# Linear attention: the last head statistics of a quad go behind the next quad's rotations on VectorE, ScalarE and GpSimd

## The edit

The diff reorders calls within `stage_h` of three engines; no operation is added, removed or altered. On ScalarE (first hunk) the square of the old quad's pair 1 goes to the front, the second square of the new quad's first pair follows the first, and the root of the old pair goes behind the fourth square. On VectorE (second hunk) three rotations come first, then the norm sum of the first pair, the old pair's variance, the fourth rotation, the norms, and the old pair's reciprocal. On GpSimd (third hunk) the multiplication of the old pair goes behind all four sums of the rotation.

```diff
@@ ScalarE
                 def stage_h(i, first=False, last=False):
+                    if not first:
+                        square_outputs(i - 1, 1)
                     v_out(i, 0)
                     square(i, 0)
-                    if not first:
-                        square_outputs(i - 1, 1)
-                        deviation(i - 1, 1)
                     square(i, 1)
                     keys_turned(i, 0)
                     queries_turned(i, 0)
                     roots(i, 0)
+                    square(i, 2)
                     v_out(i, 1)
-                    square(i, 2)
                     if not first:
                         outputs_turned(i - 1, 0, 1)
                     square(i, 3)
+                    if not first:
+                        deviation(i - 1, 1)
                     keys_turned(i, 1)
                     roots(i, 1)
@@ VectorE
                 def stage_h(i, first=False, last=False):
 
-                    rope(i, 0)
+                    for c in range(3):
+                        rope(i, c)
+                    squares_summed(i, 0)
                     if not first:
                         variance(i - 1, 1)
-                    rope(i, 1)
+                    rope(i, 3)
+                    norms(i, 0)
                     if not first:
                         deviation(i - 1, 1)
-                    rope(i, 2)
-                    squares_summed(i, 0)
-                    rope(i, 3)
-                    norms(i, 0)
                     squares_summed(i, 1)
                     settle(dH, b * NQ + i, "ss1")
                     masked(i, 0)
@@ GpSimd
                     rotated(i, 0)
                     rotated(i, 1)
+                    rotated(i, 2)
+                    rotated(i, 3)
                     if not first:
                         normal(i - 1, 1)
-                    rotated(i, 2)
-                    rotated(i, 3)
                     value_weights(i, 0)
```

## What the kernel has to compute

```python
q = q * cos + _rotate_half(q) * sin
k = k * cos + _rotate_half(k) * sin
q = q / jnp.maximum(jnp.linalg.norm(q, axis=-1, keepdims=True), eps)
k = k / jnp.maximum(jnp.linalg.norm(k, axis=-1, keepdims=True), eps)
...
out = jnp.einsum('blhd,blhde->blhe', q, M)
mu = jnp.mean(out, axis=-1, keepdims=True)
var = jnp.mean(jnp.square(out - mu), axis=-1, keepdims=True)
out = (out - mu) / jnp.sqrt(var + 1e-05)
return out.reshape(B, L, D) @ Wo.T
```

## The kernel as it stood

| what | value |
|---|---|
| time, median of 3 runs | 5421.66 us (5419.1 to 5459.97) |
| time of the profiled execution | 5429.9 us |
| span of the profiled execution | 5428.1 us |
| TensorE busy, of the span | 4669.1 us (86%) |
| VectorE / ScalarE / GpSimd busy | 2848.7 / 1823.7 / 1544.2 us |
| start of one quad, 1167 to 1182 us: TensorE busy, granted clock | 13.25 of 15.00 us, 1.00 |
| rest of that quad, 1182 to 1208 us: TensorE busy, granted clock | 25.32 of 26.00 us, 1.00 |
| root of the old quad's pair 1 on ScalarE (L1175), its reciprocal on VectorE (L1744) | 0.31 us, 0.29 us |

### Its profile

The page is one execution under the profiler, slowest core; times in us unless marked ns, Lnnn a source line. Parts: engine busy times, 40 slices in busy tenths (PEclk is TensorE's granted clock), DMA queues, the critical chain, the costliest instruction groups (busy, mean ns, idle before and its releaser), DMA issues.

```text
span 5428.1 us, 145852 instructions
## 1 busy us (share of the span) xinstructions
PE 4669.1 (86%) x54254; PEld 3783.2 (70%) x54254; DVE 2848.7 (52%) x8133; ACT 1823.7 (34%) x4162; POOL 1544.2 (28%) x2206
## 2 busy tenths in 40 slices
PE   6989879897989969898798979899698978888698
PEld 6678757775677857787576856778577866776476
DVE  4345655565545654555555655466545655555432
ACT  1323333343323433333233333243333332344211
POOL 0123312241224411332123412243113322244244
PEclk8989979997999979998799979999699988989699
DMA  3001001000110001000010001100010100100233
GB/s 140 20 14 31 20 8 48 28 25 14 32 31 27 18 14 53 19 26 20 11 46 27 25 14 32 31 27 18 14 54 19 30 19 27 36 1 1 69 104 85
DMA packets 124659, 173.28 MB, mean 32 GB/s; under 512 B 6565, under 2 KB 116258, under 8 KB 122018
## 3 DMA queue, kind: packets, MB, share of 16 engines
q1 hardware_dynamic: 117794, 155.18, 9.4%
q0 software_dynamic: 6528, 13.51, 0.9%
HBM read 123.45 MB, written 45.23 MB: 31 GB/s over the span
## 4 chain that ended last, share of the span: by engine, by line
PE 59%; issue 18%; DVE 10%; POOL 7%; ACT 3%; DVEq 1%; DMA 1%; POOLq 0%; ACTq 0%; SPq 0%
PE PS L626 10%; PE PS L456 7%; PE PS L644 7%; PE PS L480 4%; PE PS L448 4%; PE PS L965 3%; PE PS L802 3%; PE PS L846 2%; POOL U L2023 2%; PE PS L975 2%; PE PS L828 2%; PE PS L748 2%; POOL qk L1984 2%; POOL U L2027 2%; PE PS L698 1%
## 5 line engine op out<-in xcount | busy, mean ns | idle before, releaser
L626 PE MATMUL PS<-xT,W 96*128 96x448 f32 x1344 | 559.1, 576 | 34.2 <-DVE U L1552 29.1
L1006 ACT ACTIVATE xT<-PS 96x448 f32<-96x448 f32 x560 | 289.0, 536 | 631.1 <-PE PS L448 625.1
L626 PEld LDWEIGHTS PS<-xT,W 96*128 96x128 f32 x1344 | 270.5, 203 | 292.0 <-issue 282.7
L480 PE MATMUL PS<-W,xs 128*112 128x192 f32 x2240 | 418.8, 338 | 44.7 <-issue 18.6
L1941 POOL TENSOR_TENSOR hc<-hc,W 112x768 f32 x112 | 202.7, 1810 | 887.9 <-DVE xh L1358 887.9
L644 PE MATMUL PS<-W,U 128*112 128x192 f32 x2688 | 450.2, 328 | 0.7 <-ACT U L1058 0.7
L644 PEld LDWEIGHTS PS<-W,U 128*112 128x112 f32 x2688 | 434.0, 177 | 3.5 <-ACT U L1058 1.8
L1058 ACT ACTIVATE U<-PS,W 128x448 f32<-128x448 f32 x336 | 213.1, 634 | 655.1 <-PE PS L626 655.1
L1710 DVE TENSOR_TENSOR U<-PS,W 112x336 f32<-112x336 f32 x896 | 391.9, 499 | 61.6 <-PE PS L802 52.2
L448 PE MATMUL PS<-W,xh 112*96 112x112 f32 x2240 | 347.4, 295 | 88.5 <-DVE xh L1358 75.2
L1721 DVE TENSOR_TENSOR U<-PS,cq 112x384 f32<-112x384 f32 x448 | 183.9, 452 | 443.0 <-PE PS L846 442.7
(11 more groups left out here) (288 smaller groups left out, 8783.4 us busy)
## 6 DMA issues: line engine op xcount, KB each, us to landing
xs<-xin SPq DMA_DIRECT2D x112, 560.0 KB, 4.1
U<-packed SPq DMA_DIRECT2D x16, 1440.0 KB, 6.2
rows<-h SPq DMA_DIRECT2D x56, 343.0 KB
out<-U SPq DMA_DIRECT2D x56, 336.0 KB, 2.9
W<-wi SPq DMA_DIRECT2D x16, 576.0 KB, 5.0
hc<-wo_e SPq DMA_DIRECT2D x16, 576.0 KB, 5.8
W<-packed SPq DMA_DIRECT2D x1, 5472.0 KB, 15.6
W<-packed SPq DMA_DIRECT2D x1, 3840.0 KB, 13.9
```

Of the source, the lines that this page charges most:

```text
L480: m = mm(o, xs[:, p, plane, (2 * j + row) * OUTW:(2 * j + row + 2) * OUTW], conv_w[:, tap, :], start=tap == 0, stop=tap == TAPS - 1, skip_ ...
L626: m = mm(PS[:, 2 + f % 4, 0:4 * T], halves["fc1"][:, k, f * 128:(f + 1) * 128], xT[:, k, :, :].rearrange("p c t -> p (c t)"), start=k == 0 ...
L1006: A(xT[:, :, 2 * p:2 * p + 2, :], bank(bk, DH, 4 * T).rearrange("p (k c t) -> p k c t", k=2, c=2), ACT.Copy).then_inc(S["xt_ready"], 1)
```

## A guess before measuring

TensorE was taken to bound the attention stage, with time to give only at each quad's start, at most 1.75 us. 48 x 0.95 = 46 us; 5421.7 - 46 = 5376 us, range 5350 to 5414 us.

## Timing with the edit

Change in run time: -1.4%.

The changed kernel takes 5361.66 us (median of 4 runs, 5356.49 to 5367.83), the kernel before 5427.55 us (median of 4 runs, the three of the table among them). The ratio is 0.9856, with a 95% interval of 0.9827 to 0.9884: 1.4% faster, which is 66 us by the two medians (60 us against the 5421.66 us from which the forecast started). The forecast was 46 us and, as the likeliest case, less than 1%.

The account below looks back on a forecast made before the run.

Parts of the forecast that it names:

- the likeliest case: Whole kernel: a time within 1% of before, chance 0.60; faster by over 1% had 0.33, slower by over 1% 0.07.
- The main cause, and the wait it rests on: Attention quad's start: VectorE idles 2.70 us for ScalarE's square, delaying later rotations and scores; fourth rotation could start 1.45 us sooner.
- The gain per quad: Attention stage: 0.95 us taken for each of 48 quads, 46 us in all.
- its 1.45, 0.9 and 0.25 us: Within a quad: fourth rotation 1.45 us sooner, masks gain about 0.9, second turning of outputs may wait some 0.25.
- What is given back: Old root (0.31 us) and reciprocal (0.29 us) precede the norm sum; late GpSimd normalisation may delay output turning some 0.25 us.
- The step that failed: Attention stage: TensorE's granted clock is 1.00, so its own work should keep its length; no gain counted.
- The other side, 5436 us through late masks: Attention stage: reciprocal waits for the late root, masks and value weights come 0.3 us later; slower by over 1%: chance 0.07.

## Afterwards

### Why the prediction was too small

The time was 5361.66 us, 66 us below before; the forecast was 5376 us with "within 1%" as the likeliest case. The range of 5350 to 5414 us held the time; the size and the likeliest case were wrong. Two things made the kernel faster. The later rotations of a quad no longer wait behind VectorE's variance, 0.89 us in each of 48 quads or 43 us, as forecast; and TensorE's clock no longer fell in the middle quads (those neither first nor last of an image), 31 us in the two profiles, which the forecast had put at nothing. This second part is why the gain was larger than forecast. Parts that were not changed took 12 us more, and more time at the lower clock there can account for up to 11 of them.

- **The main cause, and the wait it rests on: right.** The forecast said that VectorE, idle 2.70 us until ScalarE had squared the old quad's sums, held back the later rotations and with them TensorE's scores. With that square alone moved to the front of ScalarE's quad, all else as before, an undisturbed quad took 39.42 us (40.83 before, 39.94 with the whole change) and the kernel 5332.4 us, ratio 0.9798 (0.9767 to 0.9829), more than the whole change brings. The change's main effect is this one wait off the way of the rotations; putting the square back in the changed kernel cost nothing (39.95 us a quad), because there the variance itself stands behind three rotations.
- **The gain per quad: near, 0.95 us forecast and 0.89 us measured.** The scores moved 1.48 us forward within the quad (7.46 to 5.98 us after its first GpSimd sum; 1.45 forecast), the masks 1.11 us (0.9 forecast). 48 x 0.89 = 43 us, against 46. The forecast doesn't say how 0.95 comes out of its 1.45, 0.9 and 0.25 us, so that it lies so close is in part luck: the masks gained more than it said, and what is given back was larger too.
- **What is given back: right in kind, and partly too small.** The forecast named the old quad's root and reciprocal ahead of the second norm sum, and GpSimd's normalisation behind all four sums. Both are there: VectorE's reciprocal waits 1.29 us for the root, and TensorE's turning of old outputs waits 0.46 us (0.25 forecast); the projection of these outputs then waits another 0.34 us, which the forecast didn't have. With only the root moved ahead of the fourth square the undisturbed quad went from 39.94 to 39.34 us and the kernel to 5325.9 us (ratio 0.9786, 0.9742 to 0.9830): the place of that one root cost more than half a microsecond in each quad.
- **The step that failed: "TensorE's granted clock is 1.00 here, so its own work should keep its length".** It was read from one quad. Ten of the 40 middle quads of the profile before ran partly at 0.50 of the clock (1.2 GHz, not 2.4), right behind the stretch in which TensorE waited: one of 46.61 us at a mean clock of 0.85 stood beside one of 40.80 us at 1.00. All ten falls began within 1.4 us of the scores' start. The changed kernel, with those waits shorter, had no such middle quad. The term taken as zero was worth 31 of the 73.8 us by which the attention stages became shorter from the one profile to the other. With the old order kept and TensorE given matmuls of no use in its two gaps, the undisturbed quad stayed at 40.8 us and the kernel still became 47 us faster (5392.3 against 5439.5 us, ratio 0.9906, 0.9882 to 0.9930): idle time of TensorE, and not the order of the other engines, brought the clock down in the middle quads. With the gaps filled one of the 40 fell, at another place.
- **The other side, 5436 us through late masks, did not come about.** The reciprocal did wait for a root behind the fourth square, as that sentence said, but the masks still started 1.11 us earlier than before.

In the profiles the added matmuls took 42 us off the attention stages (2271.7 to 2229.4 us), more than the change's 31 us of clock. How this relates to the 47 us run by run stays open: one execution of each kernel was traced, and the clock differs between runs. Of 11 runs of the kernel before, the fastest took 5424.67 us at a mean granted clock of 0.906, the slowest 5470.29 us at 0.897. Why the clock fell in ten of the 40 quads and not in the others, with the same waits, is open too.

### What to carry to other kernels

Where an engine works strictly in order, look for the one early instruction whose wait shifts all that follows, and first try to bring its input sooner: here one square moved on one engine beat a rearrangement of three. When a gap in front of TensorE closes, read the granted clock of every repetition of the stage, not of one: short waits that look worth 0.9 us each can cost several us now and then, and the profile shows it as the same matmuls taking longer. After moving work behind other work, ask which engine waits for it next; half a microsecond a quad was lost to a 0.30 us root that stood one place too late.

### What the runs showed of the hardware

- TensorE's clock fell to 0.50 right behind a stretch in which the engine was busy 2.43 of 4.00 us and waited in two short pieces, 0.86 and 0.71 us. In the stretch from 1056 to 1060 us it was back at 1.00. It did not fall in every quad: with nearly the same waits (0.83 and 0.71 us in an undisturbed one), 30 of the 40 middle quads stayed at 1.00. The Trainium skill, page "TensorE: Matmul & The Clock Gate", Part 1, says that the gate follows how busy the engine has been recently; this trace agrees: with matmuls in those gaps that compute nothing of use, 39 of the 40 middle quads stayed at 1.00.
- In the changed kernel VectorE's clamp of the second norms, 112x48 out of and into SBUF, took 0.81 us in place of 0.18:

```profile
1170.19 2.28 POOL L2003 TENSOR_TENSOR U<-U,ck 112x576 f32<-112x576 f32 x2
...
1171.71 0.81 DVE L1701 TENSOR_SCALAR nrm<-nrm 112x48 f32<-112x48 f32 x1
```

  It ended at 1172.52 us, 0.05 us after GpSimd's two products (1172.47). With the root early it came after the products (1161.54, they ended at 1161.46) and took 0.18. 48 x 0.63 = 30 us, which is the added busy time of VectorE (31 us). It was so in 48 of the kernel's 112 such clamps. The masks that ran beside the same products, with PSUM as an input, took 1.75 us as ever. The Trainium skill, page "SBUF — State Buffer", section "Who interferes with whom", says that such an operation of VectorE can need a port pair that it shares with GpSimd, and then waits for GpSimd's whole instruction; this trace agrees. It did not set the end here: the next masks waited for TensorE's scores.
